# A third operand slot for the tile building of a graph network, and gathers that wait for built tiles

**Trace summary.** One profiled execution on the slowest core, in us unless ns is written; L12 is line 12 of the kernel. 1 busy time (PEld: TensorE's weight loads), 2 busy tenths in 40 slices (PEclk: granted clock), 3 DMA queues, 4 the chain that ended last, 5 costly groups with the idle time before them and its releaser, 6 DMA issues.

```text
span 2701.2 us, 57333 instructions
## 1 busy us (share of the span) xinstructions
PE 2058.5 (76%) x21651; PEld 1751.4 (65%) x21651; DVE 1311.9 (49%) x4332; ACT 988.4 (37%) x2429; POOL 1711.7 (63%) x1663
## 2 busy tenths in 40 slices
PE   5665666776776777777877777778778888998998
PEld 4455555565665656666666666666666777787886
DVE  4655555555555555555555555555555552111122
ACT  4333344444444434344444444444444442000111
POOL 5777777777777777777777777777777771000000
PEclk9988888888888888888888889888989889999997
DMA  2355445444444444444333333333333225999995
GB/s 62 98 169 170 158 158 164 156 153 158 139 147 143 129 126 136 119 126 120 108 115 106 95 107 95 84 93 85 76 82 73 68 63 214 402 378 378 374 352 157
DMA packets 422307, 414.26 MB, mean 153 GB/s; under 512 B 288447, under 2 KB 374063, under 8 KB 415885
## 3 DMA queue, kind: packets, MB, share of 16 engines
q1 hardware_dynamic: 369965, 357.37, 38.2%
q0 software_dynamic: 52064, 53.17, 9.8%
HBM read 258.64 MB, written 151.74 MB: 152 GB/s over the span
## 4 chain that ended last, share of the span: by engine, by line
POOL 61%; issue 19%; DMA 10%; PE 8%; SPq 2%; DVE 0%; DVEq 0%; ACT 0%; POOLq 0%
POOL rows L603 61%; DMA stage<-adjacency 8%; PE pair L1024 4%; SPq L449 1%; PE pair L1031 1%; DMA stage<-in_src_dram 1%; PE pair L1014 1%; PE pair L1037 1%; SPq L425 1%; PE pair L856 0%; PE pair L1045 0%; PE pair L952 0%; DVEq L1348 0%; DMA table<-h 0%; DVE nodes L1353 0%
## 5 line engine op out<-in xcount | busy, mean ns | idle before, releaser
L603 POOL DMA_INDIRECT rows<-table,idx x1616 | 1659.5, 1027 | 502.3 <-issue 492.1
L715 ACT COPY stage<-pair 128x300 f32<-128x300 f32 x1616 | 622.9, 414 | 696.3 <-PE pair L938 693.5
L938 PE MATMUL pair<-bld 128*128 128x300 bf16 x4848 | 815.3, 316 | 4.6 <-DVE bld L1314 4.6
L915 PE MATMUL pair<-w1b,rings 128*128 128x128 f32 x1616 | 313.1, 354 | 547.7 <-DVE rings L1290 547.6
L915 PEld LDWEIGHTS pair<-w1b,rings 128*128 128x128 f32 x1616 | 265.7, 249 | 605.0 <-DVE rings L1290 604.6
L938 PEld LDWEIGHTS pair<-bld 128*128 128x128 bf16 x4848 | 551.8, 120 | 135.0 <-DVE bld L1314 7.9
L1314 DVE TENSOR_TENSOR bld<-bld,part 128x512 bf16<-128x512 bf16 x1212 | 434.0, 414 | 0.0
L1308 DVE TENSOR_TENSOR bld<-iota_lo,lo 128x512 bf16<-128x512 f16 x404 | 172.4, 427 | 478.4 <-PE pair L938 476.0
L1310 DVE TENSOR_SCALAR bld<-iota_key,key 128x300 bf16<-128x300 f16 x1616 | 380.8, 299 | 0.0
L1290 DVE TENSOR_TENSOR rings<-rows,pair 128x512 f32<-128x512 f32 x202 | 138.5, 686 | 478.3 <-DMA rows<-table,idx 478.3
L1024 PE MATMUL pair<-stage,h 125*64 125x96 f32 x5870 | 297.5, 252 | 27.8 <-DMA stage<-adjacency 24.8
(11 more groups left out here) (133 smaller groups left out, 812.3 us busy)
## 6 DMA issues: line engine op xcount, KB each, us to landing
stage<-adjacency SPq DMA_DIRECT2D x270, 480.0 KB, 9.3
rings<-in_edge_attr_dram SPq DMA_DIRECT2D x202, 256.0 KB, 3.1
adjacency<-stage SPq DMA_DIRECT2D x28, 1200.0 KB
rows<-table,idx POOLq DMA_INDIRECT x1616
adjacency<-stage SPq DMA_DIRECT2D x20, 1080.0 KB
adjacency<-stage SPq DMA_DIRECT2D x20, 960.0 KB
adjacency<-stage SPq DMA_DIRECT2D x20, 840.0 KB
adjacency<-stage SPq DMA_DIRECT2D x20, 720.0 KB
```

Of the source, the lines that this page charges most:

```text
L603: pool.indirect_dma_start(out=rows[:, slot, t, :], out_offset=None, in_=table, in_offset=bass.IndirectOffsetOnAxis(ap=idx[:, g, t:t + 1], ...
L715: act.copy(tiles[:, g % STAGE, :, t * WT:(t + 1) * WT], build_bank[i % 3][:, 0:KEYS].rearrange("p (h w) -> p h w", w=WT)).then_inc(tile_ke ...
L915: last = pe.matmul(bank[:, a * P:(a + 1) * P], eaT[:, slot, a, :], w1b2[:, :], start=True, stop=True)
L938: last = pe.matmul(build_bank[i % 3][:, 0:KEYS], hot_w[q % 2][k][:, :, u], hot_key[q % 2][:, u, :], start=(k == 0), stop=(k == PARTS - 1))
```

**Starting point.**

- time, median of 3 (lowest, highest): 2703.04 us (2702.43, 2718.89)
- profiled execution: its own time, its span: 2703.04 us, 2701.2 us
- busy: PE, DVE, ACT, POOL: 2058.5, 1311.9, 988.4, 1711.7 us
- first and last gather start: 92.6 us, 2243.3 us
- chain that ended last: POOL 61%, issue 19%, DMA 10%, PE 8%
- GB/s over the span: 152

**Computes.**

```python
h = relu(layernorm(x))
# layer 0
msg = relu(concat([h[src], edge_attr_64]) @ W1 + b1) @ W2 + b2
agg = segment_sum(msg, dst, num_segments=6250)
x = x + relu(concat([h, agg]) @ U1 + c1) @ U2 + c2
h = relu(layernorm(x))
# layer 1
x = x + segment_sum(h[src] * edge_weight[:, None], dst, num_segments=6250)
```

**Change tried.** The operands of quads get three slots instead of two: quad q is made once the tiles of quad q-3 are built, and TensorE reads slot q mod 3. On GpSimd, gathers t = 2, 4 and 6 of each group g from 3 on wait until `(g - 1) * 8 + t` tiles are built, that is, the first t tiles of the group in front. The branch on `fast` is taken before these gathers instead of after them; in the other branch they are issued as before.

```diff
+QUADS = 3
...
-        bld = sb("bld", [P, 2 * (QW + PARTS * QW + KW)])
+        bld = sb("bld", [P, QUADS * (QW + PARTS * QW + KW)])
...
-            def gather(table, g, slot):
+            def gather(table, g, slot, behind=None):
                 for t in range(T):
+                    if behind is not None and t % 2 == 0 and t:
+                        pool.wait_ge(behind, (g - 1) * T + t)
                     pool.indirect_dma_start(
...
-            def gather1(g):
+            def gather1(g, behind=None):
                 if g >= RING:
                     pool.wait_ge(pre_made, g - RING + 1)
-                gather(table1, g, g % RING)
+                gather(table1, g, g % RING, behind)
...
-            for g in range(GROUPS):
+            for g in range(RING):
                 gather1(g)
-            pool.wait_ge(pre_made, GROUPS)
             pool.wait_ge(fast_made, 2)
             fast = pool.value_load(fast_i[0:1, 0:1], min_val=0, max_val=1)
             with pool.If(fast > 0):
-                pool.nop()
+                for g in range(RING, GROUPS):
+                    gather1(g, tile_built)
             with pool.Else():
+                for g in range(RING, GROUPS):
+                    gather1(g)
+                pool.wait_ge(pre_made, GROUPS)
...
             def make_quad(q):
                 g, t = q // 2, q % 2 * 4
-                wait_count(dve, tile_built, 4 * (q - 1))
-                dve.tensor_tensor(hot_eq[q % 2], ...
+                wait_count(dve, tile_built, 4 * (q - QUADS + 1))
+                dve.tensor_tensor(hot_eq[q % QUADS], ...
```

More of the change, by code:

```diff
@@ L227, in build @@
         KW = 2 * KEYS
-        bld = sb("bld", [P, 2 * (QW + PARTS * QW + KW)])
+        bld = sb("bld", [P, QUADS * (QW + PARTS * QW + KW)])
         bld_bf = bld[:, :].bitcast(BF16)
-        assert 2 * GROUPS * T <= 2 * (QW + PARTS * QW + KW) and PIECES * 4 * BLK * GC <= STAGE * ROW
+        assert 2 * GROUPS * T <= QUADS * (QW + PARTS * QW + KW) and PIECES * 4 * BLK * GC <= STAGE * ROW
         def quad(at, n):
             return bld_bf[:, 2 * at:2 * at + 4 * n].rearrange("p (e t) -> p e t", t=4)
-        hot_eq = [quad(s * QW, P) for s in range(2)]
-        hot_w = [[quad(2 * QW + s * (PARTS * QW + KW) + k * QW, P) for k in range(PARTS)] for s in range(2)]
+        QUAD = QW + PARTS * QW + KW
+        hot_eq = [quad(s * QUAD, P) for s in range(QUADS)]
+        hot_w = [[quad(s * QUAD + (k + 1) * QW, P) for k in range(PARTS)] for s in range(QUADS)]
         hot_key = [bld_bf[:, 2 * at:2 * at + 4 * KEYS].rearrange("p (t c) -> p t c", t=4)
-                   for at in (2 * QW + PARTS * QW, 2 * QW + 2 * PARTS * QW + KW)]
+                   for at in (s * QUAD + (PARTS + 1) * QW for s in range(QUADS))]
         wgt = bld[:, 0:GROUPS * T].rearrange("p (g t) -> p g t", t=T)
@@ L937, in build_tile @@
                 for k in range(PARTS):
-                    last = pe.matmul(build_bank[i % 3][:, 0:KEYS], hot_w[q % 2][k][:, :, u], hot_key[q % 2][:, u, :],
+                    last = pe.matmul(build_bank[i % 3][:, 0:KEYS], hot_w[q % QUADS][k][:, :, u], hot_key[q % QUADS][:, u, :],
                                      start=(k == 0), stop=(k == PARTS - 1))
@@ L1306, in make_quad @@
                 g, t = q // 2, q % 2 * 4
-                wait_count(dve, tile_built, 4 * (q - 1))
-                dve.tensor_tensor(hot_eq[q % 2], iota_lo[:, :, :], over(lo[:, g, t:t + 4], P), ALU.is_equal).then_inc(eq_made, 1)
+                wait_count(dve, tile_built, 4 * (q - QUADS + 1))
+                dve.tensor_tensor(hot_eq[q % QUADS], iota_lo[:, :, :], over(lo[:, g, t:t + 4], P), ALU.is_equal).then_inc(eq_made, 1)
                 for u in range(4):
-                    dve.tensor_scalar(hot_key[q % 2][:, u, :], iota_key[:, :], key[:, g, t + u:t + u + 1], None,
+                    dve.tensor_scalar(hot_key[q % QUADS][:, u, :], iota_key[:, :], key[:, g, t + u:t + u + 1], None,
                                       ALU.is_equal)
@@ L1313, in make_quad @@
                 for k in range(PARTS):
-                    last = dve.tensor_tensor(hot_w[q % 2][k], hot_eq[q % 2], over(part[k][:, g, t:t + 4], P), ALU.mult)
+                    last = dve.tensor_tensor(hot_w[q % QUADS][k], hot_eq[q % QUADS], over(part[k][:, g, t:t + 4], P), ALU.mult)
                 last.then_inc(quad_made, 1)
```

**Effect.** The kernel now needs 15.3% more time.

The kernel after takes 3120.43 us (median of 10 runs, 3106.42 to 3132.16) against 2702.36 us, a ratio of 1.1535 (95% interval 1.1507 to 1.1562): 15% slower, outside the range of the prediction. The profiled execution has a span of 3117.3 us against 2701.2, so 416.1 us are to be found.

A forecast was written before the change was run, and what follows sets the result against it. The prediction took GpSimd's gathers to bound the stage. From 2703 us it added 110 us of waits for tiles and subtracted 40 us of gather stretching, giving about 2770 us, with a range of 2600 to 2860 us.

The forecast's parts named there:

- GpSimd bounds the stage and has no slack, so a wait there is not given back: GpSimd's 1,616 gathers: 1659.5 us busy plus 492.1 us of gaps make 2152 of 2703 us; any delay there stays.
- Gather 4 waits, gathers 2 and 6 find their tiles built: Gathers on GpSimd: gather 4 would wait 2.6 us in one group, hardly in the following; gathers 2 and 6 not.
- Half of 201 groups wait 1.1 us, 110 us in sum: Gather 4's waits for tiles on GpSimd: groups alternate roughly, half of 201 wait 1.1 us, adding 110 us.
- get shorter as the transfers thin out: Landing of gathered rows: it shortens as transfers thin out, so the average wait is 1.1 us, fewer than 2.6.
- The third slot alone moves only when VectorE builds its operands, and brings nothing to the path directly: VectorE's operands: TensorE and VectorE have slack, so the third slot shifts only their building time, with no direct gain.
- the 0.26 us by which such a run lengthens many gathers: Gathers beside VectorE's products: one starting 0.03 us after they began takes 1.20 us against a median of 0.945 us.
- term of -40 us: Gathers stretched by VectorE, 132 us in all: shifted overlap removes an estimated third, -40 us, direction not shown by rows.

**Why the prediction failed.**

The prediction said: about 2770 us, slower by 2.5%, in a range up to 2860 us; the waits of gather 4 cost 110 us, and 40 us come back from gathers that VectorE no longer lengthens. The direction was right and the kernel took 3120 us. The main cause of the loss is in two parts. Of the 416 us between the profiled executions, 317 us are gathers that wait for tiles (303.5 us of them gather 4 of its group), and 98 us are gathers that take longer because VectorE, with a third slot, makes its operands in unbroken runs during which a gather is held. With the waits on tiles but two slots as before the kernel took 3034.9 us, 12% more than before; with the third slot but no waits on tiles it took 2947.2 us, 9% more.

- **"GpSimd bounds the stage and has no slack, so a wait there is not given back": right for the kernel before.** Busy and idle time of the gathers account for 415 of the 416 us. But in the kernel after GpSimd alone no longer sets the pace: its share of the chain of waits fell from 61% to 20%, and the landing of the rows and TensorE's edge product and tiles came in.
- **"Gather 4 waits, gathers 2 and 6 find their tiles built": right.** In all they waited 303.5 us, nothing and 13.8 us.
- **"Half of 201 groups wait 1.1 us, 110 us in sum": the term that was mis-sized, by nearly a factor of three.** It was read from a timeline in which the gathers ran freely: one group in which gather 4 would come 2.6 us too early, and a next one in which it would come in time. Once gather 4 waits for tile 3, the groups no longer alternate. Tile 3 is built behind an edge product that waits for the rows of tile 3's own group, and gather 4 of the next group waits for that tile, so a group takes what the loop takes: 3.84 us from the product (VectorE's sum that uses the landed rows) to gather 4, some 5.4 us for four gathers, and the landing of the rows, 4.48 us in one group at 1002 us: 13.7 us against 10.7 us. 109 of the gathers 4 waited, 2.8 us on average. That this is about half of the groups is luck: 86 of them are among the first 100 groups, where nearly every one waited, and 23 behind.
- **Landing got longer, where the prediction let it only get shorter as the transfers thin out.** In the first 25 groups it was 4.82 us at the median, against 3.69 us before. With both parts of the change kept and the stores of the adjacency cut from up to 1200 KB to 240 KB (a kernel that leaves out the rest of the adjacency) it was 2.54 us there, and gather 4 waited 0.34 us on average instead of 3.03: the rows land late beside the stores.
- **"The third slot alone moves only when VectorE builds its operands, and brings nothing to the path directly": this step failed.** The engine that bounds the stage is held by VectorE's instructions. With two slots 396 of the 404 quads (VectorE's operands for four tiles) waited for TensorE, and in those waits a held gather could go on: the longest gather beside the quads took 1.97 us. With three, VectorE makes two quads in a row, some 4.4 us, and with the product and the sums in front of them more; gathers took up to 5.2 us, and the slot alone cost 242 us. With the slot kept, no waits on tiles, and VectorE made to pause about 0.1 us before each quad, the kernel took 2674.4 us. The prediction saw the 0.26 us by which such a run lengthens many gathers, and took the effect for one of overlap that might go either way; it did not ask what ends a held gather. So its term of -40 us had the wrong sign: the gathers took 98 us longer. Of the gain that it hoped for 24 us came, and only with the pauses (1635.7 us of gathers against 1659.5).
- **The clock of TensorE lengthens the loop, which the prediction left out.** From 400 to 800 us its granted clock was 0.76 of full speed on average, a mix of its two levels (1.2 and 2.4 GHz), against 0.83 before. The edge product took 2.08 us at a granted clock of 0.50, after idle times of 3.3 and 4.6 us, and 1.16 us at 1.00, in the kernel before after 0.77 us of idle time; but 1.16 us at 1.00 also stands in the kernel after behind 3.1 us of idle time, so the idle time just before it does not decide alone. Over all groups this product grew by 58 us (371.5 - 313.1), and tile 3 comes behind it. How much of the 317 us hangs on that was not tried.

The forecast took the waits from the order of instructions and sized them by the state of the kernel before. What was missing is that a wait can close a loop, and that a slot which takes a wait away from one engine can take the breaks away in which another engine works.

**What to carry to other kernels.**

Before a gate is put on the engine that bounds a stage, follow what the gate waits for back to that engine's own work: if it closes a loop, add up the loop's latencies, landing included, and compare the sum with the period, instead of counting how often the gate would have bound in the free run. Where GpSimd issues indirect DMAs beside a busy VectorE, look for rows of these DMAs that are longer than the shortest, and at where VectorE's unbroken run ends; an idle moment of VectorE that looks like waste may be what lets them through. A buffer more for VectorE is then no free gain, and a wait of VectorE on its own last instruction can pay: here it took 273 us off the kernel with the third slot alone.

**What the runs showed of the hardware.**

An indirect DMA on GpSimd that is caught under VectorE's work (here bf16 `tensor_tensor` and f16 to bf16 `tensor_scalar`) mostly goes on not at the end of the instruction that it met but at the end of the unbroken run: with the third slot and no waits on tiles, 101 of 118 long gathers ended 0.82 us after VectorE stood still, which, counted back by the 0.945 us of an undisturbed gather, is 0.12 to 0.13 us before it did. That VectorE stands still is not needed, though: ten others went on at the same distance from the end of a quad while small instructions followed without a break (for example the gather of 4.56 us at 887.34 us, behind which an f32 sum over 125 x 320 ran on), and four inside a quad. Which instructions hold a gather was not tried. A short stand is enough: with a pause before each quad, a gather at 106.18 us met a run that ended 0.52 us after its start, VectorE began again 0.03 us later, and the gather took 1.33 us. Not every gather that starts in such a run is held: in the same trace of the third slot without waits on tiles, one at 1006.25 us took 1.19 us, and the next one 3.57 us. What decides that was not tried.

The Trainium skill, page "SBUF — State Buffer", section "Who interferes with whom", says that VectorE, in its two-port modes, and GpSimd share one pair of ports, which whoever comes first holds for the whole of its instruction. The traces agree that the gather is blocked and not throttled (those 101 end at the same distance from the run's end, wherever in it they began), but the hold spans a run of instructions, up to 4.3 us, and not one. The same section of the Trainium skill takes `tensor_tensor` to hold only the read side, which descriptor generation does not need, and calls this inferred; here the held gathers stayed held through three `tensor_tensor` in a row (1.08 us), so the measurement differs for these gathers. They also read their row numbers from the tile `idx`; whether that is why, no run here tells.
